# Mamba block and ternary FFN: no warming products, x and w_x in smaller transfers, last FFN units in other banks and by tiles, a new order of all steps

## The edit

The six warming products and the wait for them go. The first half batch of x comes in two transfers of one tile, and its normalization is done tile by tile. w_x comes in three transfers (blocks 0, 1 to 2, 3 to 5) instead of two, each followed by its own high part; the table of columns is loaded by the queue of SyncE, behind the second of them, and no longer by that of ScalarE. The FFN output of unit 2 stands in pE. The last unit is normalized tile by tile: the centring runs beside the power, and one operation scales and adds. The list of steps is new from end to end; the diff shows where it begins, where the first z products stand, and its end.

```diff
+WX_PARTS = (slice(0, 1), slice(1, 3), slice(3, 6))
-WARMS = 6
...
-    ("add tap1", 11), ("warm", 0), ("ln1", 0), ("x state", 7), ("uT hi", 0), ("store", 1), ("warm", 1), ("tap1", 10),
-    ("u", 0), ("a log", 0), ("x state", 3), ("ln1", 1), ("ln1 pow", 0), ("ln1 pow", 1), ("w hi", 0), ("warm", 2),
-    ("warm", 3), ("warm", 4), ("scale state", 7), ("uT hi", 1), ("uT lo", 0), ("u", 1), ("uT lo", 1), ("store", 0),
...
-    ("tap1", 9), ("taps", 3), ("decay", 2), ("split sums", 0), ("dt", 1), ("B G copy", 1), ("decay", 3),
-    ("ln1 pow", 3), ("tap0", 8), ("tap0", 9), ("conv in", 9), ("conv in", 10), ("tap0", 10), ("wout scale", 0),
-    ("abs sums", 0), ("dt decay", 0), ("diff lhs", 1), ("z", 0), ("z", 1), ("x token", 1), ("decay", 4),
-    ("diff lhs", 2), ("split sums", 1), ("sums", 0), ("xT", 0), ("decay", 5), ("z", 2), ("conv in", 11), ("z", 3),
-    ("head sums", 0), ("x token", 2), ("z", 4), ("w2", 0), ("scale state", 0), ("head sums", 1), ("mix", 0),
-    ("abs sums", 1), ("diff", 0), ("decay", 6), ("new state", 0), ("conv in", 12), ("taps", 4), ("z silu", 5),
...
-    ("down", 8), ("down", 9), ("skip", 7), ("hidden lo", 0), ("hidden hi", 6), ("u2T", 3), ("hidden hi", 7),
-    ("ln2 pow", 1), ("hidden lo", 2), ("add inter", 7), ("u2", 2), ("u2T hi", 2), ("gelu", 8), ("attn pow", 2),
-    ("ffn pow", 0), ("hidden hi", 8), ("gelu", 9), ("residual", 1), ("hidden lo", 4), ("ln2 pow", 2),
-    ("ffn stats", 3), ("gelu", 10), ("hidden hi", 9), ("hidden hi", 10), ("u2", 3), ("down", 10), ("down", 11),
-    ("gelu", 11), ("hidden hi", 11), ("u2T hi", 3), ("up", 12), ("up", 13), ("gelu", 12), ("gelu", 13), ("up", 14),
-    ("up", 15), ("gate pow", 3), ("hidden lo", 6), ("attn pow", 3), ("ffn out", 3), ("ffn pow", 1), ("hidden lo", 8),
-    ("down", 12), ("down", 13), ("residual", 2), ("gelu", 14), ("ln2 pow", 3), ("residual", 3), ("hidden lo", 10),
-    ("down", 14), ("down", 15), ("gelu", 15), ("ffn pow", 2), ("ffn pow", 3),
+    ("ln1 first", 0), ("ln1 first", 1), ("ln1 pow first", 0), ("ln1 pow first", 1), ("u first", 0), ("u first", 1),
+    ("uT", 0), ("ln1", 1), ("uT hi", 0), ("ln1 pow", 1), ("w hi", 0), ("uT lo", 0), ("u", 1), ("uT", 1), ("a log", 0),
+    ("w hi", 1), ("conv in", 0), ("uT hi", 1), ("w lo", 0), ("w hi", 2), ("uT lo", 1), ("conv in", 1), ("w hi", 3),
+    ("conv in", 2), ("w lo", 1), ("conv in", 3), ("ln1", 2), ("ln1", 3), ("ln1 pow", 2), ("conv in", 4), ("tap0", 0),
...
+    ("conv in", 8), ("dt copy", 1), ("add tap1", 0), ("abs sum", 0), ("dt", 0), ("dt", 1), ("add tap1", 1), ("z", 0),
+    ("softplus", 0), ("softplus", 1), ("softplus exp", 0), ("add tap1", 2), ("softplus", 2), ("conv in", 9),
+    ("softplus", 3), ("softplus", 4), ("mask", 0), ("softplus", 5), ("z silu", 0), ("softplus", 6), ("softplus", 7),
+    ("silu", 0), ("softplus", 8), ("z", 1), ("softplus", 9), ("tap1", 5), ("softplus", 10), ("softplus", 11),
+    ("tap1", 6), ("softplus", 12), ("softplus", 13), ("add tap1", 3), ("tap0", 5), ("softplus", 14),
+    ("step decay", 0), ("sums", 0), ("z silu", 1), ("dt floor", 0), ("taps", 2), ("wout lo", 0), ("z", 2),
+    ("sum exps", 0), ("log dt", 0), ("conv in", 10), ("b2", 0), ("log dt rows", 0), ("silu", 1), ("dt decay", 0),
+    ("add tap1", 4), ("tap0", 6), ("head sums", 0), ("conv in", 11), ("tap1", 7), ("split sums", 0), ("z silu", 2),
+    ("add tap1", 5), ("tap0", 7), ("z", 3), ("silu", 2), ("chunk decay", 0), ("taps", 3), ("diff rhs", 0),
+    ("tap1", 8), ("head sums", 1), ("tap0", 8), ("diff rhs", 1), ("abs sums", 0), ("z silu", 3), ("silu", 3),
+    ("add tap1", 6), ("z", 4), ("silu", 4), ("split sums", 1), ("silu", 5), ("add tap1", 7), ("diff lhs", 0),
...
+    ("hidden hi", 7), ("u2T lo", 2), ("attn pow", 3), ("down", 6), ("x1", 3), ("up", 8), ("hidden lo v", 7),
+    ("up", 9), ("ln2 stats", 3), ("gelu", 8), ("down", 7), ("hidden hi", 8), ("ln2 pow", 3), ("gelu", 9), ("up", 10),
+    ("ffn stats", 1), ("u2", 3), ("hidden lo", 8), ("up", 11), ("hidden hi", 9), ("u2T", 3), ("gelu", 10),
+    ("ffn pow", 1), ("hidden lo v", 9), ("down", 8), ("u2T hi", 3), ("gelu", 11), ("u2T lo", 3), ("down", 9),
+    ("hidden hi", 10), ("up", 12), ("residual", 1), ("hidden lo", 10), ("ffn out", 1), ("hidden hi", 11), ("up", 13),
+    ("store", 2), ("hidden lo v", 11), ("store", 3), ("gelu", 12), ("down", 10), ("gelu", 13), ("hidden hi v", 12),
+    ("down", 11), ("hidden hi v", 13), ("hidden lo v", 12), ("up", 14), ("ffn stats", 2), ("up", 15), ("gelu", 14),
+    ("hidden lo v", 13), ("ffn pow", 2), ("down", 12), ("hidden hi v", 14), ("gelu", 15), ("hidden lo v", 14),
+    ("down", 13), ("hidden hi v", 15), ("residual", 2), ("down", 14), ("hidden lo v", 15), ("residual", 3),
+    ("ffn out", 2), ("down", 15), ("store", 5), ("last stats", 0), ("store", 4), ("last stats", 1), ("last pow", 0),
+    ("last center", 0), ("last pow", 1), ("last center", 1), ("last out", 0), ("last out", 1), ("store", 6),
+    ("store", 7),
...
-            return pD[:, j * DM:(j + 1) * DM] if n < UN - 1 else (pD, pY)[j][:, 0:DM]
+            bank_of = {UN - 1: (pD, pY)[j], UN - 2: pE}.get(n, pD)
+            return bank_of[:, 0:DM] if n == UN - 1 else bank_of[:, j * DM:(j + 1) * DM]
...
-            load_x(0)
+            for j in range(J):
+                load(X[:, j, :], xv[0, 0][:, j, :], x_first[j])
             load_x(1)
-            load(wx_f[:, 0:3], w_x[:, 0:3], w_ld["wx0"])
-            load(wx_f[:, 3:6], w_x[:, 3:6], w_ld["wx1"])
+            load(wx_f[:, 0:1], w_x[:, 0:1], w_ld["wx0"])
+            load(wx_f[:, 1:3], w_x[:, 1:3], w_ld["wx1"])
+            load(colp[:], cols, w_ld["cols"])
+            load(wx_f[:, 3:6], w_x[:, 3:6], w_ld["wx2"])
...
+            def ln1_pow_first(t):
+                pool.wait_ge(consts, 2)
+                pool.wait_ge(ln1_ve, t + 1)
+                nc.gpsimd.tensor_tensor(rs1[:, t:t + 1], ve1[:, t:t + 1], mhalf[:, 0:1],
+                                        ALU.pow).then_inc(ln1_rstd, 1)
+
...
+            def last_pow(j):
+
+                t = T - J + j
+                pool.wait_ge(lnf_ve, UN - 1 + j + 1)
+                nc.gpsimd.tensor_tensor(rsf[:, t:t + 1], vef[:, t:t + 1], mhalf[:, 0:1],
+                                        ALU.pow).then_inc(lnf_rstd, 1)
+
...
+            def ln1_first(t):
+
+                dve.wait_ge(x_first[t], 16)
+                nc.vector.bn_stats(st1[:, t, :], X[:, t, :])
+                dve.drain()
+                nc.vector.bn_aggr(mv1[:, t, :], st1[:, t, :]).then_inc(ln1_mv, 1)
+                dve.wait_ge(ln1_mv, t + 1)
+                nc.vector.tensor_scalar(ve1[:, t:t + 1], mv1[:, t, 1:2], EPS, None, ALU.add).then_inc(ln1_ve, 1)
+
+            def u_first(t):
+                dve.wait_ge(ln1_rstd, t + 1)
+                nc.vector.tensor_scalar(u[:, t, :], X[:, t, :], mv1[:, t, 0:1], rs1[:, t:t + 1], ALU.subtract,
+                                        ALU.mult).then_inc(u_ready, 1)
+
...
             def ffn_stats(n):
-                if n == UN - 1:
-                    dve.wait_ge(down_first, 1)
-                    stats(stf, lambda j: f_out(n, j), mvf, n, lnf_mv, (down_ps, 4 * n + 4))
-                else:
-                    dve.wait_ge(down_ps, 4 * n + 4)
-                    stats(stf, lambda j: pD[:, j * DM:(j + 1) * DM], mvf, n, lnf_mv)
+                dve.wait_ge(down_ps, 4 * n + 4)
+                stats(stf, lambda j: f_out(n, j), mvf, n, lnf_mv)
                 add_eps(mvf, vef, n, lnf_mv, lnf_ve)
+
+            def last_stats(j):
+
+                t = T - J + j
+                dve.wait_ge(*((down_ps, 4 * UN) if j else (down_first, 1)))
+                nc.vector.bn_stats(stf[:, j, :], f_out(UN - 1, j))
+                dve.drain()
+                nc.vector.bn_aggr(mvf[:, t, :], stf[:, j, :]).then_inc(lnf_mv, 1)
+                dve.wait_ge(lnf_mv, t + 1)
+                nc.vector.tensor_scalar(vef[:, t:t + 1], mvf[:, t, 1:2], EPS, None, ALU.add).then_inc(lnf_ve, 1)
+
+            def last_center(j):
+                t = T - J + j
+                f = f_out(UN - 1, j)
+                dve.wait_ge(lnf_mv, t + 1)
+                nc.vector.tensor_scalar(f, f, mvf[:, t, 0:1], None, ALU.subtract).then_inc(f_centred, 1)
+
+            def last_out(j):
+                t = T - J + j
+                dve.wait_ge(f_centred, j + 1)
+                dve.wait_ge(lnf_rstd, UN - 1 + j + 1)
+                dve.wait_ge(res_ready, t + 1)
+                dve.wait_ge(xbc_ready, B * CH)
+                dve.wait_ge(out_st[t % OUTS], 16 * (t // OUTS))
+                nc.vector.scalar_tensor_tensor(ob[t % OUTS], f_out(UN - 1, j), rsf[:, t:t + 1], x1[UN - 1][:, j],
+                                               ALU.mult, ALU.add).then_inc(ob_ready, 1)
 
             def ffn_out(n):
...
-                if n == UN - 1:
-                    for j, t in enumerate(tiles(n)):
-                        f = f_out(n, j)
-                        nc.vector.tensor_scalar(f, f, mvf[:, t, 0:1], rsf[:, t:t + 1], ALU.subtract,
```

(109 more changed lines are left out.)

73 lines of the change are left out of this document (8 added, 65 removed), and 10 rows, old and new, of the table ORDER.

## What the kernel has to compute

```python
def _mamba2(x, in_proj_w, conv_w, conv_b, dt_bias, A_log, D, norm_w, out_proj_w):
    zxbcdt = x @ in_proj_w.T                      # x: (2 per core, 512, 256) -> z 512, xBC 768, dt 8
    z, xBC, dt = ...
    xBC = silu(depthwise_conv(xBC, conv_w, 4 taps, causal) + conv_b)   # -> x 512, B 128, C 128
    dt = softplus(dt + dt_bias)
    A = -exp(A_log)
    def step(S, inp):                             # 8 heads of 64, state 128
        S = exp(dt_t * A) * S + (x_t * dt_t) B_t
        y_t = S C_t
    y = (y + D * x) * silu(z)
    y = y * rsqrt(mean(y * y) + 1e-05) * norm_w
    return y @ out_proj_w.T

def ffn(x, W1, b1, W2, b2):                       # W1 (1024, 256), W2 (256, 1024), rounded to -1, 0, 1
    return gelu(x @ ternary(W1).T + b1) @ ternary(W2).T + b2

u = layernorm(x)
x = x + layernorm(u + _mamba2(u, ...))
x = x + layernorm(ffn(layernorm(x), ...))
```

## The kernel as it stood

| | before |
|---|---|
| median of 3 runs | 148.67 us (148.67 to 149.15) |
| the profiled execution, its own time | 149.64 us |
| span of its slowest core (core 4) | 147.8 us |
| TensorE busy | 128.1 us (87%) |
| VectorE busy | 117.4 us (79%) |
| ScalarE busy | 106.2 us (72%) |
| GpSimd busy | 97.5 us (66%) |

### Profiler output for the unedited kernel

The page is one execution under the profiler, slowest core; times in us unless marked ns, Lnnn a source line. Parts: engine busy times, 40 slices in busy tenths (PEclk is TensorE's granted clock), DMA queues, the critical chain, the costliest instruction groups (busy, mean ns, idle before and its releaser), DMA issues.

```text
span 147.8 us, 2987 instructions; the slowest of 8 cores (145.5 to 147.8 us)
## 1 busy us (share of the span) xinstructions
PE 128.1 (87%) x949; PEld 103.5 (70%) x949; DVE 117.4 (79%) x256; ACT 106.2 (72%) x201; POOL 97.5 (66%) x129
## 2 busy tenths in 40 slices
PE   7459999577979999999998989999999999998830
PEld 5238875364857765776874767799799998887820
DVE  0385796899947989999989999999998699464952
ACT  3048699996999899999977467673929947937500
POOL 7327699694197489499969966897875947605010
PEclk9955999987999999999999999999999999999995
DMA  3999920000000000000000000000000100200202
GB/s 97 213 274 340 320 118 0 0 7 2 0 0 2 0 4 0 0 0 4 0 0 0 7 2 4 0 0 0 4 0 0 51 25 2 71 0 2 75 1 71
DMA packets 3411, 6.27 MB, mean 42 GB/s; under 512 B 578, under 2 KB 2628, under 8 KB 3140
## 3 DMA queue, kind: packets, MB, share of 16 engines
q1 hardware_dynamic: 3252, 6.04, 13.4%
q10 hardware_dynamic: 144, 0.04, 0.2%
HBM read 5.03 MB, written 1.05 MB: 41 GB/s over the span
## 4 chain that ended last, share of the span: by engine, by line
PE 45%; issue 16%; ACT 14%; DVE 13%; POOL 4%; DMA 3%; DVEq 1%; POOLq 1%; ACTq 0%
PE pT L1228 6%; PE pZ L1403 6%; PE pC L1425 5%; PE pC L1454 5%; PE pZ L1300 5%; PE pY L1377 4%; DMA X<-x 3%; ACT L1024 3%; PE pC L1265 3%; DVE acc L755 3%; PE pE L1334 3%; ACT sz L1090 2%; PE pG L1365 2%; DVE ve L721 2%; PE pE L1386 2%
## 5 line engine op out<-in xcount | busy, mean ns | idle before, releaser
L1207 ACT ACTIVATE w_f<-pC,colp 128x256 f32<-128x256 f32 x32 | 13.2, 473 | 8.7 <-PE pC L1425 8.0
L755 DVE SCALAR_TENSOR_TENSOR acc<-pC,colp,acc 128x510 f32<-128x510 f32 (+2 forms) x24 | 16.5, 738 | 0.9 <-ACT xbc L1079 0.5
L1425 PE MATMUL pC<-wz_hi,w_t 128*128 128x256 f32 x64 | 16.4, 294 | 0.3 <-ACT w_f L1207 0.2
L1425 PE MATMUL pC<-wz_lo,w_t 128*128 128x256 f32 x64 | 15.7, 282 | 0.0
L1454 PE MATMUL pC<-w_t,uTh 128*128 128x256 f32 x56 | 14.3, 292 | 0.3 <-DVE uTl L971 0.3
L1454 PE MATMUL pC<-w_t,uTl 128*128 128x256 f32 x56 | 13.5, 278 | 0.0
L1425 PEld LDWEIGHTS pC<-wz_hi,w_t 128*128 128x128 f32 x64 | 12.1, 190 | 1.6 <-issue 0.9
L1024 ACT ACT_TABLE_LOAD x10 | 12.8, 1283 | 0.2
L601 POOL TENSOR_TENSOR acc<-acc,xbc 128x511 f32<-128x511 f32 x10 | 12.6, 1282 | 0.0
L544 POOL TENSOR_TENSOR rsf<-vef,mhalf 128x2 f32<-128x2 f32 x4 | 3.0, 751 | 14.5 <-DVE vef L721 14.5
L1265 PE MATMUL pC<-uTh,wx_hi 128*128 128x512 f32 (+1 forms) x28 | 10.8, 392 | 1.9 <-DVE acc L755 1.8
(11 more groups left out here) (196 smaller groups left out, 435.8 us busy)
## 6 DMA issues: line engine op xcount, KB each, us to landing
w_f<-w SPq DMA_DIRECT2D x2, 1024.0 KB, 13.6
X<-x SPq DMA_DIRECT2D x4, 256.0 KB, 6.8
out<-acc SPq DMA_DIRECT2D x8, 128.0 KB, 1.8
wx_f<-w_x SPq DMA_DIRECT2D x2, 384.0 KB, 6.9
wz_f<-w_z SPq DMA_DIRECT2D x1, 512.0 KB, 8.7
wout_f<-w_out SPq DMA_DIRECT2D x1, 512.0 KB, 13.1
colp<-cols ACTq DMA_DIRECT2D x1, 38.5 KB, 4.4
b2f<-b SPq DMA_DIRECT2D x2, 1.0 KB
```

The source lines that it names most:

```text
L755: nc.vector.scalar_tensor_tensor(acc[q % RING][:, tap:L], conv_bank(q)[:, 0:L - tap], colp[:, w:w + 1], acc[q % RING][:, tap:L], ALU.mult, ...
L1207: nc.scalar.activation(hf[q % 2][:, c, :], pF[q % 2][:, c * HALF:(c + 1) * HALF], ACT.Gelu, bias=colp[:, m:m + 1]).then_inc(gelu_ready, 1)
L1425: last = nc.tensor.matmul(pF[q % 2][:, c2 * HALF:(c2 + 1) * HALF], w1_t[:, c, m * P:(m + 1) * P], part[n % 2][:, c, :], start=(c, k) == (0 ...
```

## Forecast, written ahead of the run

TensorE with the chains that feed it was taken as the bound, near full from 50 to 130 us. Terms 0.3 + 1.2 + 1.3 + 0.3 = 3.1 us off 148.7 gave 145.6 us, between 142.8 and 149.6.

## On the chip

Run time went down by 3.2%.

The kernel after takes 144.05 us (median of 4 runs, 143.82 to 144.39) beside 148.87 us (148.67 to 149.15) for the kernel before on the same chip: a ratio of 0.968, 95% interval 0.965 to 0.971, or 4.8 us less. The profiled execution took 144.39 us, the span of its slowest core (core 0) is 142.5 us.

The account below looks back on a forecast made before the run.

Parts of the forecast that it names:

- the convolution stage: From 24 to 40 us: early z products between the convolutions fill gaps of TensorE; 1.2 us of 4.9 counted.
- the end: Last unit, 130 to 140 us: another bank removes a 1.15 us wait, interleaved up and down products start splits earlier; 1.3 us.
- The warming products give nothing: First microseconds of TensorE: removing the products that run from 1.05 us gains nothing by itself.
- The start: First half batch by tiles: statistics begin somewhat before 5.40 us, but two short VectorE chains replace one; 0.3 us, an estimate.
- Behind the last product: Tail of the kernel: by tiles one VectorE operation is left behind the last power, statistics chains run in sequence; 0.3 us.
- The strongest way to the other side: An engine waits in line for a late step, or TensorE's clock stays lower longer and drops again: 151 us; slower, chance 0.23.

## Looking back

### Why the prediction was right in its total and wrong in most of its terms

The prediction was 145.6 us in a range of 142.8 to 149.6; the kernel takes 144.05 us, 4.8 us less than before. The direction was right; of the places, the convolution stage gave nothing. That the total came out near is in part luck: the 1.2 us counted there did not come, and the end gave three times what was counted for it. The main cause of the measured gain is the new order of the last 25 us: the stretch from the last projection product to the last down product fell from 24.5 to 20.5 us. With all the new structures (no warming products, smaller transfers, the third unit's output in another bank, the last unit by tiles) in each, and the list cut at the first up product of the third FFN unit, the kernel took, in us:

| | old order behind the cut | new order behind it |
|---|---|---|
| old order ahead of the cut | 147.74 | 143.93 |
| new order ahead of it | 149.92 | 144.05 |

The kernel before took 149.30 us beside the first three of these and 148.87 us beside the last. So the structures with the old order are worth 1.6 us, the new order behind the cut 3.8 us on top, and the new order ahead of it nothing. In the kernel of 149.92 us three steps of VectorE stood ahead of a split that they follow in the old order, and TensorE waited 1.15 us for that split, so it overstates what the old order costs.

- **The warming products give nothing.** Right. The kernel before without them took 0.999 (0.996 to 1.001) times as long. Without them TensorE reached its fast pace at 16.3 instead of 15.3 us, and at the last projection product 0.2 us of that was left.
- **The start, 0.3 us.** Mis-sized. By tiles the first transposes begin at 5.5 instead of 7.7 us (medians over the cores) and the first convolution product at 9.7 instead of 11.5 us: the first statistics, which now wait for 128 KB and not for 256 KB, start at 3.3 instead of 5.0 us. I had set two chains on VectorE against a gain of the transfer that I had not sized. How much of it reaches the last projection product depends on the order: with the old order and all new structures TensorE was still 1.6 us ahead there (147.74 us in all beside 149.30, ratio 0.991, 0.989 to 0.994), with the new order 0.6 us.
- **The convolution stage, 1.2 us.** Failed. The sentence was that the new order fills gaps of TensorE with z products. It does: 1.7 us more work from 24 to 30 us, and a granted clock of 1.00 where the slowest core had 0.83 from 30 to 40 us. But the first projection product comes at 67.3 us in both kernels, though the first convolution product comes 1.8 us earlier. From 45 to 65 us TensorE did 17.2 us of work where it had done 19.4. Between the last convolution product and the first projection product it now waits 1.9 us, 1.03 us of it for VectorE and 0.78 us for ScalarE, where it had waited 0.1 us. The step that failed is that work done earlier on TensorE is time won: the new order moved the gaps behind the convolutions. With the old order of everything ahead of the last 25 us the kernel took 143.93 us, so this term is zero in the time. I had named VectorE and ScalarE as the limit and still counted a quarter of the gaps. VectorE was busy 19.25 of 20 us from 45 to 65 us, and from 30 to 40 us ScalarE and GpSimd were the full ones (9.94 and 9.93 of 10 us). Which of the exchanges ahead of the cut causes the new waits is not shown.
- **The end, 1.3 us.** The mechanism, another bank and interleaved up and down products, was right; its size was not: 3.9 us. I had looked from 130 us on alone, at 1.15 us of waiting for the bank and 1.5 us of missing work, of which the 1.15 us are a part. The loss began at 121 us, and the counts of products show what the busy time hides: from 116 to 136 us 155 products before, 179 after. And the two halves of the step were not separate terms: all new structures, the other bank among them, with the old order left the stretch at 24.45 us, since a wait of 1.05 us for a split took the place of the 1.15 us for the bank. That split stood behind the third unit's output in VectorE's line, and the output waited 1.32 us for its residual. The new order with the old bank, and with that output moved ahead again, took 155.5 us. In the forms tried, bank and order shorten the stretch by 3.9 us together and by nothing one by one.
- **Behind the last product, 0.3 us.** Measured 0.8 us (6.2 to 5.4 us, medians over the cores). With the old order and the new structures it is 0.7 us, so it comes from the structures, in all likelihood from the normalization by tiles; that alone was not measured. Two operations of VectorE, not one, are left behind the last power.
- **The strongest way to the other side**, that an engine waits in line for a step that is late and the clock drops in the gap (151 us). It is not what this change did, but the mechanism is real, and dearer than I had said: with TensorE's old order and the other engines' new one behind the same point the kernel took 152.8 us, the other way round 155.2 us. That is 3.3 and 6.0 us above the kernel before, where 2.3 us had been forecast, with waits of TensorE of 3.3 and 4.9 us. The granted clock of the slowest core was 0.76 from 132 to 136 us in the first, and 0.50 from 128 to 132 us in the second. That TensorE without early products loses time by its clock did not come about: on the slowest core its products reach their fast pace at 14.4 us after, and at 14.9 us before.

What is left open: which of the exchanges in the last 25 us are needed. The experiments moved TensorE's line or all the others, and neither mixture was better than all old. Nor is it shown that an order made for the old bank could not do as well.

### What to carry to other kernels

Look at the order of steps on in-order engines as one thing across all engines: here an order that was better with all lines was 3 to 5 us worse than the old one when only some took it, and the freed bank was worth nothing until the steps behind it were moved. An earlier finish of one stage is not a lead by itself: count the products that the new order put behind it. Here the 1.8 us of the earlier start were spent by the first projection product under the new order, while under the old order 1.6 us of lead still stood at the last projection product. And compare counts of instructions in equal windows rather than busy time.

### What the runs showed of the hardware

In these kernels the granted clock of the profile is wrong before its first change. In the kernel after and in the kernel before without warming products it reads 1.00 from the start, yet products of 256 columns follow each other every 0.21 us up to 13.4 us (15.5 us in the latter), and every 0.115 us from the moment the pace changes (14.4 and 16.3 us; products of 512 columns lie between). At 256 columns in 0.21 us that is the lower of the two levels, 1.2 GHz. The timeline of TensorE in the kernel without warming products, around 13 us, with the window's own row:

```profile
12.92 0.41 PE L1264 MATMUL pC<-uTh,wx_hi 128*128 128x256 f32 x1
13.14 0.41 PE L1264 MATMUL pC<-uTl,wx_hi 128*128 128x256 f32 x1
13.35 0.41 PE L1264 MATMUL pC<-uTh,wx_hi 128*128 128x256 f32 x1
```

```profile
12.00:18.00 6.00, 6.00 (x30) 5.74 (x31) 4.01 (x11) 3.57 (x6) 4.07 (x4) 1.00 1.00 320
```

The Trainium skill, TensorE: Matmul & The Clock Gate, section Back-to-back issue gap, gives columns divided by 1.2 GHz as the distance at the lower level, 213 ns here, and the distance measured agrees. In section Seeing it yourself the same page warns that the records of the clock have been seen to be unreliable; this case agrees, in that the first stretch at the lower level is missing from them.

The warming products, 4.2 us of TensorE in the rows, moved the change of pace only from 16.3 to 15.3 us, while the first convolution product came at 11.9 without them and at 11.5 us with them (medians over the cores of the kernel before without and with them).
